# Self-attention scores as pairs of 64-row matmuls into two banks, with masks and maxima in pairs

### What does this kernel compute?

```python
q = jnp.concatenate([Q, Qr], axis=1)
k = jnp.concatenate([Kn, Kr], axis=1)
scores = jnp.einsum('bhqd,bhkd->bhqk', q, k) / jnp.sqrt(jnp.float32(DH))
mask = jnp.tril(jnp.ones((Sq, Sq), bool))
scores = jnp.where(mask[None, None], scores, -jnp.inf)
attn = jax.nn.softmax(scores, axis=-1)
out = jnp.einsum('bhqk,bhkd->bhqd', attn, V)
```

### What was edited?

The keys are spread over four heads instead of eight, so that rows 0 to 63 and rows 64 to 127 hold two separate block-diagonal matrices. A pair of chunks is then two products of 64 rows, one in each half of the partitions, into banks 0 and 1. TensorE issues the pair of chunks 4i and 4i+1 ahead of the tile's first attention step and that of 4i+2 and 4i+3 ahead of its third; VectorE does two masks and then two maxima in one place. The scores in SBUF have four buffers instead of two. Three tiles of the expert part that used the memory of the spread keys move elsewhere.

```diff
-    c[:, C_HEAD:C_HEAD + 8] = p[:, None] // DH == np.arange(8)[None, :]
+    c[:, C_HEAD:C_HEAD + CH] = (p[:, None] // DH) % CH == np.arange(CH)[None, :]
...
-        kbd = sb("kbd", [128, 2, 2, 8, T])
+        kbd = sb("kbd", [128, 2, 2, CH, T])
...
-        mx = sb("mx", [128, 2, CH])
-        sc_s = sb("sc_s", [128, 2, CH, T])
+        mx = sb("mx", [128, 4, CH])
+        sc_s = sb("sc_s", [128, 4, CH, T])
...
-        shT = carve(spare, 6 * T).rearrange("p (r k t) -> p r k t", r=2, k=3)
-        sdn_s = carve(spare, 3 * D).rearrange("p (k n) -> p k n", k=3)
-        by = carve(spare, RB * D).rearrange("p (r n) -> p r n", r=RB)
+        shT = sb("shT", [128, 2, 3, T])
+        sdn_s = v_s[:].rearrange("p r h d -> p (r h d)")[:, 0:3 * D].rearrange("p (k n) -> p k n", k=3)
+        by = scr[0][:, 2 * CH * T:2 * CH * T + RB * D].rearrange("p (r n) -> p r n", r=RB)
...
-            sp.wait_ge(pe_scores, NC * B)
+            sp.wait_ge(pe_weighed, NC * B)
...
                 nc.gpsimd.tensor_tensor(
                     kbd[:, b % 2, g, :, :],
-                    qkT[:, b % 2, 2 + g, :].unsqueeze(1).to_broadcast([128, 8, T]),
-                    tab[:, C_HEAD:C_HEAD + 8].unsqueeze(2).to_broadcast([128, 8, T]), ALU.mult).then_inc(pool_keys_spread, 1)
+                    qkT[:, b % 2, 2 + g, :].unsqueeze(1).to_broadcast([128, CH, T]),
+                    tab[:, C_HEAD:C_HEAD + CH].unsqueeze(2).to_broadcast([128, CH, T]), ALU.mult).then_inc(pool_keys_spread, 1)
...
-            def scores(n):
-                b, c = n // NC, n % NC
-                g = c // 2
-                if c == 0:
+            def score_pair(m):
+
+                b, g = m // 2, m % 2
+                if g == 0:
                     pe.wait_ge(act_qk_T, b + 1)
-                if c % 2 == 0:
-                    pe.wait_ge(pool_keys_spread, 2 * b + g + 1)
-                if n >= 2:
-                    pe.wait_ge(dve_masked, n - 1)
-                h0 = (c % 2) * CH
-                o = bank[n % 2][:].rearrange("p (h k) -> p h k", h=CH)
-                mm(o, qkT[:, b % 2, g, :], kbd[:, b % 2, g, h0:h0 + CH, :], start=True, stop=True).then_inc(pe_scores, 1)
+                pe.wait_ge(pool_keys_spread, m + 1)
+                if m >= 1:
+                    pe.wait_ge(dve_masked, 2 * m)
+                for half in range(2):
+                    rows = slice(64 * half, 64 * half + 64)
+                    o = bank[half][:].rearrange("p (h k) -> p h k", h=CH)
+                    mm(o, qkT[rows, b % 2, g, :], kbd[rows, b % 2, g, :, :], start=True, stop=True).then_inc(pe_scores, 1)
...
             def attention(n):
-                if 0 <= n < NC * B:
-                    scores(n)
                 if 0 <= n - 2 < NC * B:
                     prob_transpose(n - 2)
...
             pe.wait_ge(act_ctx_keys, 4)
+            pe.wait_ge(act_ctx_values, 4)
             for i in range(B):
...
+                score_pair(2 * i)
                 attention(NC * i)
...
-                if i == 0:
-                    pe.wait_ge(act_ctx_values, 4)
                 attention(NC * i + 1)
...
                 if tiles(i + 2):
                     front_project(i + 2)
+                score_pair(2 * i + 1)
                 attention(NC * i + 2)
...
-            def mask_max(n):
+            def mask(n):
                 s = bank[n % 2][:].rearrange("p (h k) -> p h k", h=CH)
                 dve.wait_ge(pe_scores, n + 1)
-                if n >= 2:
-                    dve.wait_ge(act_exp, n - 1)
-                V.scalar_tensor_tensor(sc_s[:, n % 2, :, :], s, DH ** -0.5, maskb.unsqueeze(1).to_broadcast([128, CH, T]),
+                if n >= 4:
+                    dve.wait_ge(act_exp, n - 3)
+                V.scalar_tensor_tensor(sc_s[:, n % 4, :, :], s, DH ** -0.5, maskb.unsqueeze(1).to_broadcast([128, CH, T]),
                                        ALU.mult, ALU.add).then_inc(dve_masked, 1)
+
+            def row_max(n):
                 dve.wait_ge(dve_masked, n + 1)
-                V.tensor_reduce(mx[:, n % 2, :], sc_s[:, n % 2, :, :], op=ALU.max, axis=AX.X, negate=True).then_inc(dve_row_max, 1)
+                V.tensor_reduce(mx[:, n % 4, :], sc_s[:, n % 4, :, :], op=ALU.max, axis=AX.X, negate=True).then_inc(dve_row_max, 1)
...
-            def chunk(n):
-                if 0 <= n < NC * B:
-                    mask_max(n)
+            def pair(m):
+                if m >= 0:
+                    mask(2 * m)
+                    mask(2 * m + 1)
+                    row_max(2 * m)
+                    row_max(2 * m + 1)

             for i in range(-2, B):
-                chunk(NC * i)
+                pair(2 * i)
                 if 0 < i + 2 < B:
                     x_normalize(i + 2)
                 if tiles(i + 1):
                     q_out(i + 1)
-                chunk(NC * i + 1)
                 if tiles(i - 2):
                     residual_attention(i - 2)
                     x1_normalize(i - 2)
-                chunk(NC * i + 2)
+                pair(2 * i + 1)
                 if tiles(i + 2):
                     latent_variance(i + 2)
                 if tiles(i - 1):
                     out_normalize(i - 1)
                 if tiles(i + 2):
                     latent_normalize(i + 2)
-                chunk(NC * i + 3)
                 if 0 < i + 3 < B:
                     x_variance(i + 3)
```

More of the change, by code:

```diff
@@ L938, in exps @@
                 for h in range(CH):
-                    last = nc.scalar.activation(pr_s[:, n % 2, h, :], sc_s[:, n % 2, h, :], ACT.Exp,
-                                                bias=mx[:, n % 2, h:h + 1])
+                    last = nc.scalar.activation(pr_s[:, n % 2, h, :], sc_s[:, n % 4, h, :], ACT.Exp,
+                                                bias=mx[:, n % 4, h:h + 1])
                 last.then_inc(act_exp, 1)
```

### What does the profiler show before the change?

How to read it: one execution, slowest core, us unless ns; L and a number is a source line. 1 busy time by engine, 2 the same in 40 slices (tenths; PEclk the granted TensorE clock), 3 DMA queues, 4 the chain that set the end, 5 groups by cost and what they waited for, 6 DMA issues and landing times.

```text
span 330.9 us, 4990 instructions
## 1 busy us (share of the span) xinstructions
PE 289.2 (87%) x1492; PEld 208.6 (63%) x1493; DVE 179.4 (54%) x474; ACT 136.0 (41%) x363; POOL 120.5 (36%) x122
## 2 busy tenths in 40 slices
PE   3979798989999999999898999889979887879971
PEld 1545566566767767778766686667657555557750
DVE  1354868285787875564268638834323333233346
ACT  2546667257575757566315362112212221213120
POOL 1132416032333342310017400466656666665410
PEclk9999997698999999999999999999979999999995
DMA  7999871000000010001000110023222223332156
GB/s 230 245 351 369 223 193 34 0 0 0 2 1 3 0 29 2 1 3 44 1 2 0 63 65 0 2 63 95 81 81 94 81 79 79 91 84 68 59 176 236
DMA packets 20396, 26.72 MB, mean 81 GB/s; under 512 B 2640, under 2 KB 18138, under 8 KB 20378
## 3 DMA queue, kind: packets, MB, share of 16 engines
q1 hardware_dynamic: 16250, 17.31, 17.5%
q0 software_dynamic: 2976, 8.13, 8.4%
q10 hardware_dynamic: 1152, 1.05, 0.9%
HBM read 20.32 MB, written 6.16 MB: 80 GB/s over the span
## 4 chain that ended last, share of the span: by engine, by line
PE 54%; DVE 15%; issue 9%; another core or an unknown queue 8%; POOL 5%; DMA 4%; ACT 3%; SPq 1%; ACTq 0%; DVEq 0%; POOLq 0%
PE bank L821 7%; PE bank L828 6%; PE bank L506 5%; PE bank L523 5%; PE bank L483 4%; PE bank L513 3%; PE bank L544 2%; PE bank L813 2%; DVE qk L1205 2%; DMA gu_s<-expert_out 2%; PE bank L467 2%; DVE lat L1228 2%; PE bank L600 2%; POOL rs L371 1%
## 5 line engine op out<-in xcount | busy, mean ns | idle before, releaser
L932 ACT ACTIVATE prT<-bank 128x512 f32<-128x512 f32 (+1 forms) x63 | 30.8, 489 | 88.4 <-PE bank L813 41.1
L939 ACT ACTIVATE pr_s<-sc_s,mx 128x128 f32<-128x128 f32 x128 | 40.8, 392 | 12.8 <-DVE mx L1200 12.8
L821 PE MATMUL bank<-gu_s,bxT 128*128 x124 | 42.9, 470 | 0.0
L1457 DVE COPY kbd<-bank 128x256 f32<-128x256 f32 x31 | 13.2, 425 | 52.8 <-PE bank L828 30.8
L446 POOL DMA_INDIRECT expert_out<-kbd,prT x31 | 30.7, 989 | 27.8 <-DVE kbd L1457 22.6
L366 POOL TENSOR_TENSOR rs<-ve,halfpow 128x1 f32<-128x1 f32 x16 | 8.8, 553 | 72.6 <-DVE ve L1177 72.6
L506 PE MATMUL bank<-kbd,qkT 128*128 128x512 f32 x64 | 35.3, 635 | 0.0
L441 POOL DMA_INDIRECT qx_s<-ffn_in,prT x31 | 30.2, 975 | 13.8 <-issue 8.8
L828 PE MATMUL bank<-dn_s,prT 88*128 x124 | 32.6, 387 | 0.0
L523 PEld LDWEIGHTS bank<-v_s,prT 128*128 128x128 f32 x256 | 31.9, 196 | 0.7 <-issue 0.7
L523 PE MATMUL bank<-v_s,prT 128*128 128x17 f32 x256 | 31.8, 257 | 0.3
(11 more groups left out here) (172 smaller groups left out, 497.2 us busy)
## 6 DMA issues: line engine op xcount, KB each, us to landing
gu_s<-in_w_gu SPq DMA_DIRECT2D x8, 704.0 KB, 10.7
dn_s<-in_w_dn SPq DMA_DIRECT2D x4, 704.0 KB
qx_s<-in_ctx_in SPq DMA_DIRECT2D x2, 512.0 KB, 7.4
ffn_in<-x_s SPq DMA_DIRECT2D x4, 256.0 KB, 2.1
cv_s<-expert_out SPq DMA_DIRECT2D x4, 256.0 KB, 3.6
gu_s<-expert_out SPq DMA_DIRECT2D x4, 256.0 KB, 5.9
out<-x_s ACTq DMA_DIRECT2D x8, 128.0 KB, 2.6
sgu_s<-in_s_gu_d SPq DMA_DIRECT2D x1, 704.0 KB, 6.4
```

The costliest lines, as they stand in the source:

```text
L821: last = mm(bank[2 + par][:, 0:2 * I], bxT[:, par, k, :], gu_s[:, k, bass.ds(e, 1), :], start=k == 0, stop=k == KD - 1)
L932: copy = lambda o, i: nc.scalar.activation(o, i, ACT.Copy)
L939: last = nc.scalar.activation(pr_s[:, n % 2, h, :], sc_s[:, n % 2, h, :], ACT.Exp, bias=mx[:, n % 2, h:h + 1])
```

### What were the times without the change?

| what | value |
| --- | --- |
| time of the profiled execution | 332.68 us |
| span of its trace | 330.9 us |
| TensorE (PE) busy | 289.2 us, 87% |
| VectorE (DVE) busy | 179.4 us, 54% |
| ScalarE (ACT) busy | 136.0 us, 41% |
| GpSimd (POOL) busy | 120.5 us, 36% |
| score matmuls (L506), 64 instructions | 35.3 us |
| key spreads on GpSimd (L378), 16 | 30.3 us |
| masks (L1197) and maxima (L1200), 32 each | 22.0 us each |
| copies of a whole bank by ScalarE (L932, 128x512) | 489 ns mean |
| TensorE busy and granted clock, 54 to 73 us | 18.87 of 19 us, 0.74 |
| TensorE busy and granted clock, 90 to 106 us | 15.23 of 16 us, 1.00 |

### Faster or slower?

Change in run time: +3.5%.

The changed kernel took 343.45 us (median of 12 runs) against 333.5 us (median of 12 runs of the kernel before): ratio 1.035, 95% interval 1.0304 to 1.0396. It is slower by 3.5%. A ratio here compares the executions within 1.5% of their kernel's fastest, ten of the changed kernel's twelve (spans of 340.3 to 342.9 us, mean granted clocks of 0.927 to 0.941), and the trace shown here is of one of the other two, of 351.21 us (span 349.4 us, clock 0.901). The kernel before had 0.963 in its trace.

What follows compares the result with a forecast made beforehand. It took a loop through TensorE, VectorE and GpSimd as the bound: five turns +0.5, start +1.7, last tiles -1.7, sum +0.5 us; full overlap would give -3.4. Between them, nearer the first, it put 332.0 us, range 326 to 338.

Steps and rivals of the forecast that it cites:

- a turn at the full clock: One batch tile's loop through TensorE, VectorE and GpSimd, 16.15 us before: forecast +0.1 us, over five turns +0.5 us.
- The pair of 64-row products: Score products on TensorE's part of a turn: halves overlap in one pass only, three steps of 0.43 us, not four: -0.43 us.
- The second mask and maximum: On VectorE between the residual's normalisation and the latent statistics: 0.68 + 0.69 us more, +1.37 us a turn.
- The latent rotation: VectorE addition beside GpSimd's key spread: 1.04 us falls to 0.19 when the spread takes 0.95 us, -0.84 us a turn.
- The start: First scores also wait for the values' last copies (1.0 us), the first maximum for a second mask: +1.7 us.
- The last tiles: Last two tiles, no latents left, waits almost TensorE alone: four pairs of score products at -0.43 us each, -1.7 us.
- The lower clock: TensorE, halves running one after the other and idling more, gets its lower clock longer: 338 us; slower by over 1%: 0.27.

### Why was the prediction wrong?

The prediction said 332.0 us, 326 to 338, no change over 1% as the likeliest; the kernel took 343.45 us, 3.5% slower than before.

**The main cause.** The second pair of masks and maxima of each tile stands on VectorE ahead of the latent statistics and of the normalised attention output, and TensorE needs both. With that one pair split again, and nothing else of the change undone, the kernel took 322.96 us (ratio to the kernel before 0.9627); with the other pair split instead it took 344.53 us. The loss has two parts. A turn of the tile loop is 15.99 us with the pair there and 14.92 us without, while TensorE works 14.60 us in both. The rest is TensorE's clock: with products that nothing reads put into its waits, and the chain left as it was, the time was 330.59 us and the mean clock 0.971 to 0.986 instead of 0.927 to 0.941 in ten of the changed kernel's twelve runs. So 12.9 of the 20.5 us come back with the waits filled, and the remaining 7.6 us only when the pair is split; some of these 7.6 us may be the price of the added products themselves.

**What of the sum held.** The prediction counted a turn at the full clock as +0.1 us, and it measured -0.16 us (15.99 against 16.15). Its three terms were right in kind:

- The pair of 64-row products, put at 1.29 us for 1.72: it took 1.06. The halves overlap wholly, not in one pass only: the pair takes what one 64-row product takes alone (1.05 us), and that is 0.19 us more than a full-height one (0.86). On the way from the latent transpose to the residual 0.51 us were won (8.09 against 8.60), where the sum had 0.43. The Trainium skill (TensorEngine Tiling (Array Packing), Key Properties) says that tiles run independently and that a change of mode drains the engine. The pair agrees with the first; no run separates a drain from other overheads in the 0.19 us.
- The second mask and maximum, put at +1.37 us: the block from the first mask to the last maximum went from 1.41 to 2.47 us, about 0.3 us less. From the residual to the latent rotation the turn became 1.19 us longer (7.66 against 6.47).
- The latent rotation, put at 0.19 us once the key spread beside it is halved: it took 0.19 us instead of 1.03, and the way from its start to the next latent transpose became 0.84 us shorter, as forecast.

The two ends of the sum held less well than they look. The start was put at +1.7 us, and the third tile's latent transpose did come 1.7 us later (40.09 against 38.37), but by luck. The x projection ahead of it began 1.31 us later (32.02 against 30.71). From there another pair of masks and maxima with its scores, ahead of that tile's latent statistics, cost 1.26 us, and the shorter rotation gave back 0.85, and the sum had counted these two for the five turns alone. The last tiles were put at -1.7 us; in the changed kernel's trace the lower clock hides them, and with the second pair split, at the full clock, they took 42.47 us against 43.92 before, -1.45.

**The step that failed** is the treatment of the clock. The lower clock was named as the way to a slower time, 338 us, but only together with halves that run one after the other. The halves did overlap, and the clock fell all the same, from 0.963 in the trace before to 0.933, the mean of ten runs; with the waits filled the time came back by 12.9 us. The sum had no term for the clock, though it held the reason for one: if the turn stays at 16 us and TensorE's work in it shrinks, the difference is waiting. TensorE's idle time went from 0.76 to 1.39 us a turn, most of it in one wait of 1.2 to 1.7 us. Six of seven waits of over 1 us in the trace have a stretch at 1.2 GHz that begins within 2 us of their end, during which TensorE was the limit at half speed. The prediction took the clock of the kernel before as given, though that trace already had stretches at the lower clock, behind waits of 0.87 us.

**What else it missed.** It followed the pair's price on the latent chain only. TensorE's wait stands elsewhere: at the weighing of the values of a tile's first chunk, which needs the bank that the normalised output frees, and that output stands behind the same pair on VectorE. The two paths close the turn together (in one turn of the changed trace the rotation ends at 112.12 us, the product behind the weighing at 112.13), so the length of the turn came out nearly as summed; what the prediction did not see is that the freed time would stand as one wait.

**How the time follows the clock.** With the waits filled the clock rose from 0.933 to 0.978 (the trace's) and the time fell by 12.9 us, 2.9 us for each hundredth; among the changed kernel's own executions a span of 349.4 us went with 0.901 and one of 341.4 us with 0.934 or 0.935, some 2.4 us for each. By that estimate the gap from 0.933 to 0.963, the clock of the trace before, is 7 to 9 us, most of the 10 us by which the kernel became slower. It is rough: in 20 later executions the kernel before had clocks from 0.949 to 0.977. The Trainium skill (TensorE: Matmul & The Clock Gate, A second HAM failure mode: psum-queue depth-cycling) describes a kernel in which TensorE idles briefly between groups of matmuls, often enough that it swings between its two clock levels. The changed kernel's trace agrees, with lower stretches behind six of seven waits of 1.09 to 2.74 us; the trace before does so in part, with a wait of 2.35 us that has none behind it.

**What stays open.** The paired order with full-height products had waits too (two of 0.79 and 0.68 us in a turn) and a clock of 0.949 to 0.961, near that of before; it was as slow, 344.18 us, through its turn of 17.08 us. The products that were put into the waits were 128 rows high. So the runs don't separate the length of one wait from the height of the products as what tips the clock. The 64-row pairs alone don't bring it down: with VectorE's old order they ran at 0.972 to 0.979. Lone 64-row products scattered from 333.05 to 351.47 us, with 44.3 us on end at the lower clock in one execution while TensorE was busy; why is not settled.

### What carries over to other kernels?

Two small operations joined on one engine are not free because their sum is the same: look at what stands behind them in that engine's program and who waits for it. When a change takes work from the busiest engine and the loop does not get shorter, the work has become waiting; price that waiting at the lower clock as well, from the stretches of the trace that already run there. A cheap test is to fill the waits with work that nothing reads: if the time falls, the clock was being lost.

### What did the runs show of the hardware?

- Work added to TensorE's waits made the kernel 12.9 us faster (343.45 to 330.59 us), through the granted clock: it was 0.971 to 0.986 instead of 0.927 to 0.941, while a turn at the full clock stayed as long (15.99 and 15.87 us).
- A pair of f32 products of 64 rows each and 512 columns, in the two halves of the partitions and into two banks, took 1.06 us; one such product alone took 1.05 us, and one of 128 rows 0.86 us. So the second half of a pair cost 0.01 us.
- TensorE stayed at the lower clock level for 44.3 us on end in one execution, busy for all of the 44.3 us.
- VectorE's addition of 128x32 elements took 1.03 us beside a GpSimd spread of 1.90 us and 0.19 us right behind one of 1.04 us. The Trainium skill (SBUF — State Buffer, SBUF: two separate sides) says that VectorE and GpSimd share a pair of ports, and that a GpSimd instruction that reads SBUF and a VectorE instruction with two SBUF inputs each hold it for their whole length, the other waiting; the durations agree, the slow addition ending 0.05 us behind the spread.
